# Loading 32 small experts' weights in the stage before their loop, with 48 zero products on TensorE at the loop's start

### What is the reference?

```python
# x: (3125, 256) after a layer norm; W1: (32, 256, 64); W2: (32, 64, 256)
logits = xf @ router_w.T + router_b
idx = jnp.argmax(logits, axis=-1)
h = jnp.einsum('nd,ndh->nh', xf, jnp.take(W1, idx, axis=0)) + jnp.take(b1, idx, axis=0)
h = jax.nn.relu(h)
out = jnp.einsum('nh,nhd->nd', h, jnp.take(W2, idx, axis=0)) + jnp.take(b2, idx, axis=0)
out = jax.nn.relu(out)
x = x + out
```

### What does the change do?

`send_rows` can now be given a function of loads that SyncE issues beside the scatter; SyncE waits for them inside that stage. The expert layer gives it its six weight loads. The three waits on the semaphore of these loads are gone from the loop's stage. In front of its pipeline TensorE does 48 products of bf16 zeros (128 x 128 by 128 x 256) into a PSUM bank that nothing else uses there. The other two callers of `send_rows` pass nothing and are as before.

```diff
-def send_rows(nc, m, picks):
+def send_rows(nc, m, picks, beside=None):
     with Stage(nc) as st:
-        sent = st.sem("sent")
+        sent, loaded = st.sem("sent"), st.sem("loaded")
         block = st.block()
+        if beside is not None:
+            @block.sync
+            def _(sp):
+                sp.wait_ge(loaded, 16 * beside(sp, loaded))
...
-    send_rows(nc, m, 1)
+    def weights_in(sp, loaded):
+        w1d = a["L2_ffn_W1"].rearrange("e (k p) h -> k p e h", p=P)
+        for k in range(KD):
+            sp.dma_start(w1[:, :, k, :], w1d[k]).then_inc(loaded, 16)
+        sp.dma_start(w2[0:HD], a["L2_ffn_W2"].rearrange("e h d -> h e d")).then_inc(loaded, 16)
+        sp.dma_start(w2[HD:HY], a["L2_ffn_b2"].unsqueeze(0)).then_inc(loaded, 16)
+        for s in range(2):
+            sp.dma_start(halves[:, s, :], a["L2_ffn_b1"][s * HD:(s + 1) * HD, :]).then_inc(loaded, 16)
+        return KD + 4
+
+    send_rows(nc, m, 1, weights_in)
...
+        WARM = 48
...
         @block.sync
         def _(sp):
-            w1d = a["L2_ffn_W1"].rearrange("e (k p) h -> k p e h", p=P)
-            for k in range(KD):
-                sp.dma_start(w1[:, :, k, :], w1d[k]).then_inc(smalls, 16)
...
         def _(pool):
             pool.sem_inc(copied, 1)
-            pool.wait_ge(smalls, 96)
...
             pe.sem_inc(done, 2)
-            pe.wait_ge(smalls, 96)
+            for k in range(WARM):
+                te.matmul(m.PS[:, 6, 0:D], m.zerob[:, 0:P], m.zerow[:, 0:D], start=True, stop=True)
             pe.wait_ge(oned, 2)
...
             act.sem_inc(active, 2)
-            act.wait_ge(smalls, 96)
```

More of the change, by code:

```diff
@@ L2470, in one_expert @@
     route(nc, m, NE, 1, P, W)
-    send_rows(nc, m, 1)
+    HY = HD + 1
+    w1 = view(m.BB, 0, NE, KD, HD)
+    w2 = m.BB[0:HY, NE * KD * HD:NE * (KD * HD + D)].rearrange("p (e d) -> p e d", d=D)
+    b1 = m.WS[0:HD, 0:NE]
+    halves = m.WS[0:HD, NE:2 * NE].rearrange("p (s k) -> p s k", s=2)
+    def weights_in(sp, loaded):
[8 more added lines that the diff above has]
+    send_rows(nc, m, 1, weights_in)
     with Stage(nc) as st:
[L2473 to L2476, removed]
+        names = ("turned", "shaped", "copied", "made", "active", "done", "ready", "oned", "biased")
+        turned, shaped, copied, made, active, done, ready, oned, biased = (st.sem(s) for s in names)
+        R = 8
+        WARM = 48
         came, stored = st.sems("came", R), st.sems("stored", R)
[L2478 to L2481, removed]
         o = 2 * NE
```

### Where does the old version spend its time?

The page is one execution under the profiler, slowest core; times in us unless marked ns, Lnnn a source line. Parts: engine busy times, 40 slices in busy tenths (PEclk is TensorE's granted clock), DMA queues, the critical chain, the costliest instruction groups (busy, mean ns, idle before and its releaser), DMA issues. The chain is left out here.

```text
span 7076.8 us, 95209 instructions
## 1 busy us (share of the span) xinstructions
PE 5214.7 (74%) x22994; PEld 3478.6 (49%) x22995; DVE 3522.3 (50%) x8494; ACT 1483.9 (21%) x3917; POOL 3388.5 (48%) x3530
## 2 busy tenths in 40 slices
PE   2767886888586788677852995799987459788645
PEld 0114554555334333366642884588864334455434
DVE  7994444444445566666662112566656232444312
ACT  0001002000232677611121221333333011000111
POOL 1636773777100676577733655366620110677222
PEclk8998998999797899878775997899998559999777
DMA  4103332333100000133321774233320223333245
GB/s 160 45 17 98 103 103 65 103 104 104 29 5 16 8 2 1 25 95 94 94 47 62 232 220 139 74 107 107 107 57 0 75 73 128 105 102 103 42 152 168
DMA packets 402836, 597.07 MB, mean 84 GB/s; under 512 B 130985, under 2 KB 305641, under 8 KB 401577
## 3 DMA queue, kind: packets, MB, share of 16 engines
q0 software_dynamic: 147584, 361.63, 18.9%
q1 hardware_dynamic: 255018, 232.69, 11.1%
HBM read 472.89 MB, written 121.17 MB: 84 GB/s over the span
## 5 line engine op out<-in xcount | busy, mean ns | idle before, releaser
L644 PE MATMUL ps<-wide 128*128 128x256 f32 x2640 | 906.5, 425 | 267.5 <-DMA wide<-table,src 139.1
L629 POOL DMA_INDIRECT wide<-table,src x880 | 855.6, 972 | 506.5 <-ACTq L94 239.1
L671 DVE TENSOR_TENSOR sums<-sums,ps 128x256 f32 x1320 | 555.4, 421 | 986.6 <-PE ps L644 982.8
L641 PE MATMUL ps<-zerow,zerob 128*128 128x256 bf16 x5280 | 797.6, 274 | 44.7 <-DVE wide L125 44.7
L644 PEld LDWEIGHTS ps<-wide 128*128 128x128 f32 x2640 | 396.1, 189 | 572.1 <-DMA wide<-table,src 375.4
L641 PEld LDWEIGHTS ps<-zerow,zerob 128*128 128x128 bf16 x5280 | 519.0, 98 | 269.6 <-DVE wide L125 46.3
L629 POOL DMA_INDIRECT wide<-table_rel,rel x440 | 431.3, 980 | 351.7 <-ACTq L94 218.0
L1569 POOL DMA_INDIRECT wide<-table_gat,work x440 | 492.1, 1118 | 179.3 <-issue 133.4
L2192 POOL DMA_INDIRECT work<-table,work x440 | 441.1, 1003 | 234.7 <-issue 123.0
L1453 POOL DMA_INDIRECT work<-table_max,work x440 | 440.0, 1000 | 175.2 <-issue 111.2
L1472 PE MATMUL ps<-wide,work 128*128 128x512 f32 x880 | 479.0, 627 | 0.0
(11 more groups left out here) (433 smaller groups left out, 9864.5 us busy)
## 6 DMA issues: line engine op xcount, KB each, us to landing
wide<-in_L_ffn_W SPq DMA_DIRECT2D x64, 1024.0 KB, 6.0
wide<-in_L_ffn_expert_w SPq DMA_DIRECT2D x90, 256.0 KB, 3.1
table_rel<-wide SPq DMA_DIRECT2D x20, 1024.0 KB, 4.4
work<-rows_in SPq DMA_DIRECT2D x62, 256.0 KB, 5.5
rows_out<-work SPq DMA_DIRECT2D x62, 256.0 KB, 5.7
work<-rec SPq DMA_DIRECT2D x110, 136.0 KB, 2.1
wide<-table,src POOLq DMA_INDIRECT x880, 2.8
rec<-work POOLq DMA_DIRECT2D x6, 2176.0 KB
```

Of the source, the lines that this page charges most:

```text
L629: nc.gpsimd.indirect_dma_start(rows[:, w % RT, :], None, table, bass.IndirectOffsetOnAxis(ap=index[:, w:w + 1], axis=0)).then_inc(gathered ...
L641: nc.tensor.matmul(m.PS[:, w % (2 * Q), 0:D], m.zerob[:, 0:P], m.zerow[:, 0:D], start=True, stop=True)
L644: nc.tensor.matmul(m.PS[:, w % (2 * Q), 0:D], S[:, w % RT, :], rows[:, w % RT, :], start=True, stop=True).then_inc(summed, 1)
L671: v.tensor_tensor(at, at, m.PS[:, s, 0:D], ALU.add).then_inc(added, 1)
```

### How long did it take before?

| what | value |
|---|---|
| time, median of 3 runs | 7083.55 us (7080.03 to 7084.12) |
| the profiled execution's own time | 7078.6 us |
| its span in the trace | 7076.8 us |
| mean granted TensorE clock | 0.866 of full speed |
| PE busy | 5214.7 us (74%) |
| DVE busy | 3522.3 us (50%) |
| ACT busy | 1483.9 us (21%) |
| POOL busy | 3388.5 us (48%) |

### What did the forecast say?

The prediction took the weight loads ahead of the loop and the loop's TensorE at half clock to bound the layer. From 7083.5 us it took 15 for the loads and 55 for the clock: 7014 us, range 6998 to 7071.

### Faster or slower?

New time over old: 0.9884, so faster.

The changed kernel takes 6999.05 us (median of 4 runs, 6996.63 to 7004.21), the kernel before 7081.79 us (4 runs). The ratio is 0.9884, with a 95% interval of 0.9869 to 0.9900.

The account below looks back on a forecast made before the run.

Parts of the forecast that it names:

- The clock would rise and hold: In the expert layer's loop: products directly ahead start it at 2.4 GHz, and the clock holds most of the way; 60%.
- the tile at full clock: In the loop: a tile takes perhaps 1.6 us in place of 2.63, 57 us less over 56 tiles.
- The loads: Ahead of the loop: 26 us of weight loads fit beside the scatter, slowing it 0 to 5 us; net gain 15 us.
- The slower side: Loads delay the scatter by their whole 26 us, zero products add 10 us without lasting gain: about 7094 us; slower 0.02.

### Why was the prediction right, and 15 us too cautious?

**The main cause.** The kernel became 82.7 us faster, 78% of it by TensorE's clock: the loop over 56 tiles ran at a granted clock of 0.50 (1.2 GHz) before and at 1.00 (2.4 GHz) after, and took 82.8 us in place of 147.5. The rest, 17.9 us, is the time won between the last scatter and the first tile. With the zero products put directly ahead of the loop and the weight loads left where they were, the kernel took 7024.15 us against 7080.48; with the early loads and no products it took 7059.35 us, with the loop at 0.50 to its end. In the stretch from the last scatter to the gather the loads alone save 24.0 us, the products alone 58.0 us and both 82.6 us.

**The clock would rise and hold: right, for the reason given.** The prediction said that a busy engine alone doesn't raise the clock, since TensorE was busy throughout in this loop at 0.50, but that at full clock the same work comes denser, which might keep the clock up. It gave this 60%. Two experiments show it. With two more zero products in every tile and no burst ahead, the clock rose by itself a few microseconds into the loop (7004.26 us). With eight more copies a tile on VectorE, which let it bring a tile only every 2.24 us, the loop began at 1.00, fell to 0.50 within its first tiles and took 147.2 us; with four more, a tile every 1.73 us, it stayed at 1.00. So this loop goes on at the clock that it has a few microseconds after its start: at half clock TensorE needs 2.63 us a tile, and the clock stayed down for all 147 us; at full clock it brings a tile every 1.43 us, and the clock stayed up for all 83. The products only pick which of the two it is. How far ahead they have to bring it was seen with 12: the clock rose some 3 us into the loop, and stayed up. The page "TensorE: Matmul & The Clock Gate" of the Trainium skill (Part 1: The HAM clock gate) says that "the default state is throttled, and activity releases the throttle"; the runs agree where the 48 products raise the clock, and show that being busy alone did not release it here: in the loop of before TensorE was busy 20.00 us of 20.00 and stayed at 0.50.

That 48 products would be enough, the prediction only assumed, since they stand directly ahead of the loop. It wasn't a near thing: 12 and 24 did it too. But 4 didn't (7055.99 us).

**The term that was off: the tile at full clock.** The prediction took 8 records at 0.19 us, 1.5 us, and made it 1.6 us for expert lookups and the queue's issues. That is 56 x (2.63 - 1.6) = 57.7 us, of which it used 55. The trace shows 1.43 us a tile in the steady part and 82.8 / 56 = 1.48 us over the loop, so 64.7 us were gained. The 0.1 us for lookups and issues wasn't there: they run beside the work, and TensorE was busy 19.5 of 20 us. And 0.19 us a record was borrowed from a layer whose records are larger: each loads 128 columns of weights, in 190 ns, and moves 256 columns, while half of the records here load 64 columns, in 136 ns, and move 128. That this is why a record here took only 1.43 / 8 = 0.18 us is likely, and not shown. In all this term makes up 10 of the 15 us by which the forecast was too high: 7 by the size of a tile and 3 by using 55 and not 57.7. The next term has 3, and the rest is the 1.7 us by which the median of the kernel before fell with its fourth run, and rounding.

**The loads: right, a little small.** The prediction had 26 us of loads taken off the path, up to 5 us (2 in the sum) for a slower scatter, and 7 to 11 us (9 in the sum) for the rows' load and the products: 15 us. The trace has 17.9 us: 26.1 us taken off, nothing for the scatter, and 8.1 us from the start of the stage to the first transpose. The scatter took 30.6 us from its first issue to its last with the weights beside it, 30.7 without, though the DMA engines' share rose from 0.27 to 1.10 (5550 to 5560 us in both). The scatters start one per 1.27 us with the loads and without, so here GpSimd's issuing bounds the stage, and not the DMA engines. The early loads alone were worth 23.9 us, and the 48 products gave 6.0 back.

**The slower side.** It needed the loads to delay the scatter by their whole 26 us and the products to bring nothing. The scatter kept its length within 0.1 us, and the loop became 64.7 us shorter.

### What carries over to other kernels?

When a loop keeps TensorE 100% busy and its granted clock is 0.50 all the way, work out what the same work would be at full clock: if a tile comes much faster then, and no other engine stops it, a few products of zeros directly ahead of the loop may lift it for its whole length. They should end where the loop begins (17.9 us of waiting between them undid all; shorter waits weren't tried), and in this kernel no more of them were needed than fill the time in which the first data are on their way: 12 did what 48 did, and 4 did not. The lift lasts only if the tiles then come fast enough: here a tile every 1.73 us still held the clock, and one every 2.24 us lost it. Loads put beside a stage that another engine's issuing bounds can be free: here 4 MB of them were, even at a DMA share of 1.10.

### What else the runs showed of the hardware

Such a loop may tip by itself. Without any products the kernel before took 7017.22 us in one of 13 runs and 7022.79 us in one of another 11, some 62 to 66 us below its median each time, which is about the loop's gain at full clock. Its other 34 runs had no such case. No trace of such a run was taken, and the mean granted clock of the whole program in these two (0.867 and 0.868) lies among those of the runs beside them (0.858 to 0.870). So that the clock was the cause is likely, and not shown. It is also the likeliest reading of the single 7014.62 us of the kernel that waits for its weights behind the products.

What in this loop's work leaves the clock at 0.50, although TensorE is busy throughout, stays open. A quarter of its records are transposes, part of its products use 64 or 65 of 128 columns or rows, and all of it is float32; no run changed one of these alone. That 12 products are safe on every run isn't shown either; it was so in 10 of 10.
